# Two of the four query and key projections of the first half, moved from before the attention loop into its slots 0 and 1

### Which function is being tuned?

```python
def reference(tokens, ...):                       # tokens (4, 1024, 128) f32, 8 heads of 64
    x = tokens
    xn = layernorm(x)
    # layer 0: attention (only its forward output is used) and a gated channel mix, added to x
    t = xn * rsqrt(mean(xn * xn, -1) + eps) * rms_w
    gates = sigmoid(t @ w_gates)
    q, k, v = (einsum('bnd,hde->bhne', t, w) for w in (wq, wk, wv))
    attn = softmax(where(causal, q @ k.T * 64 ** -0.5, -max), -1)
    a = einsum('bhne,hed->bnd', (attn @ v) * gates, wo)
    prev = shift_rows_by_one(xn)                  # zeros in the first row
    xr, xk = mu_r * xn + (1 - mu_r) * prev, mu_k * xn + (1 - mu_k) * prev
    f = sigmoid(xr @ W_r.T) * (square(relu(xk @ W_k.T)) @ W_v.T)
    x = x + a + f
    # layer 1: a gated delta-rule recurrence over the rows (4 heads of 32) and a GELU
    # feed-forward 128 -> 512 -> 128 with binarised weights, added to x
    xn = layernorm(x)
    return x + delta_rule(xn, W_in, W_ctrl, b_ctrl, w_q, w_k, w_v, W_out, b_out, ramp) + gelu_ffn(xn, w1, b1, w2, b2)
```

### What does the change do?

The projections of pairs two and three, counted from 0, of the first half (`project(0, 2)`, `project(0, 3)` with their copies) leave the prelude. They run in slots 0 and 1 of the loop, both in banks 6 and 7, where they had banks 0 to 3 in turn. TensorE's product `k0` moves from slot 1 to 3, ScalarE's and VectorE's `relu0` from 2 to 4, the three sigmoid steps that begin at `er0` from 3 to 5. The mix `mixed(0)` on VectorE moves from the prelude into slot 1. The waits that stood before the loop are replaced by ones at the single uses.

```diff
--- before.py
+++ after.py
@@ -412,11 +412,21 @@
             return 4 + h if s else 6
 
 
-        QUAD = {"k0": 1, "relu0": 2, "er0": 3, "turn1": 5, "turned1": 6, "v2_0": 9, "fo0": 9, "eg1": 10, "values1": 7,
+        QUAD = {"k0": 3, "relu0": 4, "er0": 5, "mixed0": 1, "turn1": 5, "turned1": 6, "v2_0": 9, "fo0": 9, "eg1": 10, "values1": 7,
                 "values1b": 14, "mixed1": 13, "sign": 14, "alpha": 14, "G1": 13, "ramp": 16, "k1": 19, "relu1": 20, "er1": 21,
                 "v2_1": 22, "fo1": 23}
 
         PROJECT_AT = (25, 27, 29, 31)
+
+        FIRST_PROJECT_AT = (0, 1)
+
+
+        def first_projection(half, pair):
+            return half == 0 and pair >= 2
+
+
+        def projection_bank(half, pair):
+            return 6 if half or first_projection(half, pair) else 2 * (pair % 2)
 
         BINARISED_AT = (33, 35)
 
@@ -770,7 +780,7 @@
             def place_q(half, pair):
                 nth = half * PAIRS + pair
                 tiles = slice(half * 4, half * 4 + 4)
-                at = (2 * (nth % 2) if half == 0 else 6)
+                at = projection_bank(half, pair)
                 act.wait_ge(S("q_projected"), nth + 1)
                 act.activation(Qp[:, tiles, pair, :], bank(at).rearrange("p (t n) -> p t n", t=4), ACT.Copy, scale=SCALE).then_inc(S("q_placed"), 1)
 
@@ -1014,14 +1024,14 @@
             even_values(0)
             turned_w3()
             even_values(1)
-            place_q(0, 2)
-            place_q(0, 3)
             for step in range(3):
                 sigmoid_step(eg[:, 0, :], 0, step)
 
 
             def extras(k):
                 quad_slot(k)
+                if k in FIRST_PROJECT_AT:
+                    place_q(0, 2 + FIRST_PROJECT_AT.index(k))
                 if k in PROJECT_AT:
                     place_q(1, PROJECT_AT.index(k))
                 if k in BINARISED_AT:
@@ -1118,6 +1128,8 @@
             def hidden(i):
                 pe.wait_ge(S("xrk_ready"), i + 1)
                 pe.wait_ge(S("w3T_ready"), 1)
+                pe.wait_ge(S("q_placed"), PAIRS)
+                pe.wait_ge(S("k_placed"), PAIRS)
                 pe.wait_ge(S("V_even"), 2 * i + 2)
                 if i:
                     pe.wait_ge(S("R_ready"), 2)
@@ -1178,10 +1190,13 @@
 
             def project(half, pair):
                 nth = half * PAIRS + pair
-                at = 2 * (nth % 2) if half == 0 else 6
-                if half == 0 and pair >= 2:
-                    pe.wait_ge(S("q_placed"), nth - 1)
-                    pe.wait_ge(S("k_placed"), nth - 1)
+                at = projection_bank(half, pair)
+                if half == 0 and pair == 2:
+                    pe.wait_ge(S("V_even"), 2)
+                    pe.wait_ge(S("V_odd"), 2)
+                if half == 0 and pair == 3:
+                    pe.wait_ge(S("q_placed"), nth)
+                    pe.wait_ge(S("k_placed"), nth)
                 if half == 1:
                     if pair == 0:
                         pe.wait_ge(S("R_ready"), 3)
@@ -1577,17 +1592,16 @@
             pe.wait_ge(S("wv_loaded"), 32)
             for t in range(4):
                 values(0, t)
-            project(0, 2)
-            project(0, 3)
             gates(0)
-            pe.wait_ge(S("V_even"), 2)
-            pe.wait_ge(S("V_odd"), 2)
             pe.wait_ge(S("causal_set"), 3)
             pe.wait_ge(S("wo_loaded"), 16)
 
 
             def turn_part(p, hh, part):
                 pe.wait_ge(S("exp_done"), 2 * p + hh + 1)
+                if p == 0 and hh == 0:
+                    pe.wait_ge(S("V_even"), 1)
+                    pe.wait_ge(S("z_ready"), 1)
                 if hh:
                     pe.wait_ge(S("PTa_copied"), parts_before(p) + part + 1)
                 elif part and narrow(p - 1):
@@ -1606,6 +1620,9 @@
                     pe.wait_ge(S("exp_done"), 2 * p)
                 elif p >= 2:
                     pe.wait_ge(S("exp_done"), 2 * (p - 1))
+                if tile == 0:
+                    pe.wait_ge(S("q_placed"), pair + 1)
+                    pe.wait_ge(S("k_placed"), pair + 1)
                 if tile == NARROW // PAIRS:
                     pe.wait_ge(S("q_placed"), PAIRS + pair + 1)
                     pe.wait_ge(S("k_placed"), PAIRS + pair + 1)
@@ -1671,6 +1688,8 @@
 
             def extras(k):
                 quad_slot(k)
+                if k in FIRST_PROJECT_AT:
+                    project(0, 2 + FIRST_PROJECT_AT.index(k))
                 if k in PROJECT_AT:
                     project(1, PROJECT_AT.index(k))
                 if k in BINARISED_AT:
@@ -1678,8 +1697,6 @@
                 front_slot(k)
 
 
-            pe.wait_ge(S("q_placed"), PAIRS)
-            pe.wait_ge(S("k_placed"), PAIRS)
             for p in range(SLOTS):
                 for those in scores_in(p):
                     scores(those)
@@ -1837,8 +1854,9 @@
                     clamp_gates(1)
                 if k == QUAD["values1"] + 1:
                     odd_values(2)
-                if k == QUAD["mixed1"]:
-                    mixed(1)
+                for i in range(2):
+                    if k == QUAD[f"mixed{i}"]:
+                        mixed(i)
                 if k == QUAD["values1b"] + 1:
                     odd_values(3)
                 if k == QUAD["alpha"]:
@@ -2200,10 +2218,7 @@
             odd_values(0)
             normalise(1)
             odd_values(1)
-            place_k(0, 2)
-            place_k(0, 3)
             clamp_gates(0)
-            mixed(0)
             gate_weights(0)
 
 
@@ -2243,6 +2258,8 @@
 
             def extras(k):
                 quad_slot(k)
+                if k in FIRST_PROJECT_AT:
+                    place_k(0, 2 + FIRST_PROJECT_AT.index(k))
                 if k in PROJECT_AT:
                     place_k(1, PROJECT_AT.index(k))
                 front_slot(k)
```

### What does the profiler show before the change?

One profiled execution on the slowest core, in us unless ns is written; L12 is line 12 of the kernel. 1 busy time (PEld: TensorE's weight loads), 2 busy tenths in 40 slices (PEclk: granted clock), 3 DMA queues, 4 the chain that ended last, 5 costly groups with the idle time before them and its releaser, 6 DMA issues.

```text
span 293.9 us, 6590 instructions; the slowest of 8 cores (291.7 to 293.9 us)
## 1 busy us (share of the span) xinstructions
PE 252.1 (86%) x2597; PEld 177.4 (60%) x2597; DVE 189.1 (64%) x460; ACT 141.1 (48%) x325; POOL 65.1 (22%) x69
## 2 busy tenths in 40 slices
PE   0898789899988899998999999987987989997864
PEld 0345455465644665675677767666775455997743
DVE  4665566946644574779775489977466774685353
ACT  2142735647443655577455544447352178645111
POOL 1120120001991000846131000040024000620600
PEclk9999999999999999999999999999999699999955
DMA  5737000000000000000000000000000000000001
GB/s 136 212 44 210 3 1 0 2 0 2 0 2 0 0 4 0 2 0 2 0 3 2 3 0 3 2 0 2 0 2 2 2 1 0 2 0 4 3 2 36
DMA packets 9694, 5.10 MB, mean 17 GB/s; under 512 B 5184, under 2 KB 9152, under 8 KB 9664
## 3 DMA queue, kind: packets, MB, share of 16 engines
q1 hardware_dynamic: 9664, 4.68, 6.5%
HBM read 4.42 MB, written 0.26 MB: 16 GB/s over the span
## 4 chain that ended last, share of the span: by engine, by line
PE 69%; DVE 14%; ACT 11%; issue 4%; DMA 1%; POOL 0%; ACTq 0%; DVEq 0%
PE ps_all L1616 11%; PE ps_all L1636 11%; PE ps_all L1599 8%; PE ps_all L1195 6%; PE ps_all L1361 5%; PE ps_all L1248 3%; ACT PT L1037 3%; PE ps_all L1437 3%; PE ps_all L1146 2%; ACT Pbuf L1046 2%; PE ps_all L1667 2%; PE ps_all L1623 2%; PE ps_all L1651 2%; PE ps_all L1350 1%; PE ps_all L1274 1%
## 5 line engine op out<-in xcount | busy, mean ns | idle before, releaser
L2241 DVE TENSOR_REDUCE nb<-ps_all 128x1 f32<-128x128 f32 (+7 forms) x64 | 45.4, 752 | 22.0 <-PE ps_all L1623 21.8
L1636 PE MATMUL ps_all<-PT,V 128*64 128x128 f32 x576 | 38.5, 277 | 11.3 <-ACT PT L1037 11.0
L1037 ACT ACTIVATE PT<-ps_all 128x384 f32<-128x384 f32 (+3 forms) x48 | 21.9, 488 | 54.2 <-PE ps_all L1599 54.2
L1046 ACT ACTIVATE Pbuf<-ps_all,nb 128x128 f32<-128x128 f32 (+7 forms) x64 | 46.8, 742 | 1.7 <-DVE nb L2241 1.6
L1599 PE MATMUL ps_all<-ident,Pbuf 128*128 128x128 f32 x288 | 43.9, 279 | 1.7 <-ACT Pbuf L1046 1.0
L1636 PEld LDWEIGHTS ps_all<-PT,V 128*64 128x64 f32 x576 | 31.4, 136 | 18.4 <-issue 17.5
L2122 DVE COPY PT<-ps_all 128x384 f32<-128x384 f32 (+3 forms) x48 | 25.2, 552 | 25.7 <-PE ps_all L1599 25.4
L1616 PE MATMUL ps_all<-K,Qp 64*128 64x512 f32 (+3 forms) x192 | 39.6, 517 | 0.1
L1599 PEld LDWEIGHTS ps_all<-ident,Pbuf 128*128 128x128 f32 x288 | 31.1, 140 | 7.6 <-issue 5.0
L1616 PEld LDWEIGHTS ps_all<-K,Qp 64*128 64x128 f32 x192 | 15.9, 185 | 15.1 <-issue 13.8
L1437 PEld LDWEIGHTS ps_all<-St,Qp 128*128 128x128 f32 x62 | 11.1, 216 | 8.3 <-DVE St L2069 5.3
(11 more groups left out here) (254 smaller groups left out, 459.3 us busy)
## 6 DMA issues: line engine op xcount, KB each, us to landing
taps<-taps_dram SPq DMA_DIRECT2D x1, 768.0 KB, 6.1
X<-in_L_attn_tokens_dram SPq DMA_DIRECT2D x2, 256.0 KB, 3.7
hT<-in_L_ffn_w_dram SPq DMA_DIRECT2D x2, 256.0 KB, 3.9
Tt<-unit_dram SPq DMA_DIRECT2D x2, 256.0 KB, 8.3
wq_sb<-in_L_attn_wq_dram SPq DMA_DIRECT2D x1, 256.0 KB, 3.9
wk_sb<-in_L_attn_wk_dram SPq DMA_DIRECT2D x1, 256.0 KB, 5.4
kqT<-in_L_attn_wv_dram SPq DMA_DIRECT2D x1, 256.0 KB, 3.5
wo_sb<-in_L_attn_wo_dram SPq DMA_DIRECT2D x1, 256.0 KB, 5.4
```

Source lines behind the costliest of these rows:

```text
L1037: act.activation(turned_weights(p, 1)[:, first * P:last * P], turn_bank(part)[:, 0:(last - first) * P], ACT.Copy).then_inc(S("PTb_copied"), 1)
L1046: act.activation(weights_of(p, hh)[:, 0:W], heads_banks(p, hh)[:, 0:W], ACT.Exp, bias=nb[:, u:u + 1], accum_out=rs[:, u:u + 1]).then_inc(S ...
L1636: ins = pe.matmul(bank(5)[64 * hh:64 * hh + 64, pair * P:(pair + 1) * P], V[:, j, (2 * pair + hh) * E:(2 * pair + hh + 1) * E], turned_wei ...
L2241: v.tensor_reduce(nb[:, u:u + 1], heads_banks(p, hh)[:, 0:W], AX.X, ALU.max, negate=True).then_inc(S("max_ready"), 1)
```

### How long did it take before?

| | before |
|---|---|
| median of 3 runs, us | 296.4 (295.8 to 296.6) |
| profiled execution, us | 295.99 |
| its span, us (slowest core; all 291.7 to 293.9) | 293.9 |
| PE busy | 252.1 us, 86% |
| DVE busy | 189.1 us, 64% |
| ACT busy | 141.1 us, 48% |
| POOL busy | 65.1 us, 22% |
| chain that ended last | PE 69%, DVE 14%, ACT 11%, issue 4% |
| granted TensorE clock, by core | 0.961 to 0.975 |

### What did the forecast say?

The prediction took TensorE to bound this stretch. Its terms, -0.15 + 0.5 us less some 0.1 us of slack, gave about +0.2 us, carried to the end: 296.6 us, range 295.4 to 297.7 us.

### Faster or slower?

Change in run time: +0.25%.

The kernel takes 297.12 us with the change (median of 22 runs, 296.04 to 297.64) and 296.1 us before it (22 runs, 295.22 to 297.26). The ratio is 1.0025, with a 95% interval of 1.0013 to 1.0037: about 0.7 us slower. The profiled executions have spans of 294.2 us (after) and 293.9 us (before), and this pair doesn't show the whole loss; it is read stretch by stretch.

The account below looks back on a forecast made before the run.

Parts of the forecast that it names:

- The projections' gain: Slots 0 and 1: moved projections cover the 0.95 us exponential wait, a new 0.8 us wait replaces it; gain 0.15 us.
- The late turned x: Slot 6: a 0.64 us sigmoid step ahead of ScalarE's copy of turned x delays TensorE by 0.4 to 0.6 us.
- The slower way that was named: First four steps: VectorE and ScalarE queues cost each 0.3 to 0.4 us, 297.8 us; slower by over 0.3% given 0.24.

### Why was the prediction nearly right, and which steps fell short?

The forecast was +0.2 us, 296.6 us in a range of 295.4 to 297.7 us, and within 0.3% as the likeliest outcome; measured are 297.12 us, +0.25%, with an interval of 0.13% to 0.37%. That the time fell into the range is in part luck: the loss was over three times the sum's, and the range was wide enough to hold a term, the clock, that the sum didn't have. The main cause of the loss is a single order on ScalarE: with the relu branch two slots on, a sigmoid step of 0.64 us stands ahead of the copy of the turned x, and TensorE, which waited 0.58 us for that copy before, waits 1.10 us. With the copy put ahead of the step and nothing else changed the kernel took 295.92 us, ratio 0.9992 (0.9981 to 1.0003) to before, where the change has 1.0025 (1.0013 to 1.0037).

**The projections' gain: right in mechanism and size.** The forecast was that 3.4 us of projections leave the prelude and return in slots 0 and 1, and that they only cover the 0.95 us wait for the first exponential. It put a new wait of 0.8 us for VectorE's copy of k, as both moved projections share one pair of banks, and a net gain of 0.15 us. The trace has a wait of 0.77 us, and the stretch from VectorE's copy of the last value tile to the second quad's transposes is 0.18 us shorter (12.33 to 12.15 us). With the second k in a bank of its own that stretch falls to 11.15 us, which shows that the shared bank, and not VectorE's list, took the gain back.

**The late turned x: right in mechanism, undersized.** The forecast gave it 0.4 to 0.6 us less 0.1 us of slack. It cost 0.66 us (3.80 to 4.46 us from transposes to values) with no slack. 0.52 us is the longer wait, 1.10 less 0.58. The other 0.14 us is a step the forecast left out; 0.13 us of it stayed when the sigmoid step was taken out of the way. By the trace it is the relu copy, which now ends just ahead of the transposes of x and so releases their bank later; no run tests this alone. The Trainium skill, "ScalarE: Activation LUTs" ("What ACT_TABLE_LOAD costs"), puts an ACTIVATE with immediate scale and bias at 186 ns + 0.833 ns per element, which makes an estimated 0.61 us for 512; the trace agrees: the steps here took 0.63 to 0.65 us and the copies 0.60 us.

**The clock: missing from the sum.** The forecast carried +0.2 us to the end at one TensorE speed. After the change four of eight cores ran the second quad's values and the scores behind them at 1.2 GHz for 3.4 us, right behind a step in which TensorE waited 0.52 us for a copy of weights and 1.10 us for the turned x; the stretch from the values to the channel mix's last product took 6.74 to 6.84 us on them, 5.24 us on the other four. Before, two of eight cores had such a drop right behind the wait for the first exponential, at 1.6 us each. Over the timed runs about 3 of 8 cores had a mean granted clock of 0.967 or less before the change, 4.7 with it, and 2.5 with the copy put ahead of the sigmoid step. With one more product inside the 1.10 us wait no core of the profile dropped at the values, and the kernel took 296.33 us, ratio 1.0017 (1.0004 to 1.0029), although it did more work. Yet 4.7 of 8 cores still had the lower mean clock, and only one core of that profile reached the values at a time at which the changed kernel had dropped, so the product isn't shown to prevent the drop. The Trainium skill, "TensorE: Matmul & The Clock Gate" (Part 1, "What's actually happening"), says that activity releases the throttle and that the clock has only two states. Every stretch in these records has a granted clock of 1.00 or 0.50, in agreement; figures between, such as 0.79, are means over windows.

**The slower way that was named didn't happen.** It was that copies, mix and relu queue up ahead of maxima and weight copies and each of the first four steps loses 0.3 to 0.4 us. Up to the second quad's transposes nothing of it shows: that stretch is 12.15 us on all eight cores after the change.

What stays open is how the loss divides. The clean path gives 0.48 us of it. The median grew by some 0.7 us (by the ratio), the mean of the core spans by 0.8 to 1.0 us (292.8 to 293.0 us in the two later series of the kernel before, 293.78 us with the change). The rest agrees with more and costlier clock drops, but no run varies the clock alone; with the copy put ahead of the sigmoid step the mean fell by 1.06 us, of which the stretch from the transposes to the values gives 0.53 us. The same 1.10 us wait brought no drop when the second k had a bank of its own and everything lay 1.0 us earlier. The traces offer a reason that no run tests: in the changed kernel the four cores that dropped reached the values 22.84 to 23.08 us after the clock's rise in the prelude, the four others after 21.63 to 22.79 us, and with the bank of its own all eight after 20.82 to 22.02 us.

### What carries over to other kernels?

Work moved into slots of an engine that waits gains only what its own hand-over doesn't take back: here the wait for the first piece's copy (0.77 us) replaced the wait that was to be filled (0.95 us), and a bank of its own for the second piece's k made the stretch 1.0 us shorter. When a side branch moves by some slots, look at each in-order engine for what it now stands in front of; here swapping two instructions of ScalarE in one slot gave back the whole loss. And judge a filled gap on TensorE by the clock too: the relu branch moved alone left slots 0 and 1 thin, all eight cores fell to half clock, and the kernel took 300.02 us, 3.8 us more than before. When a profile is to show that a clock drop went away, look at more than the count of cores: check that some of them reach the place at the same time after the clock's rise as those that dropped.

### What did the runs show of the hardware that wasn't expected?

The cores of one execution differ in their clock: of the eight with the change, running the same instructions, two stayed at 2.4 GHz until the last 15 us and six dropped twice before that, four of them first at the second quad's values (37 us) and two first at 205 us, and all six again at 228 to 229 us. The cores lined up by the time from the clock's rise in the prelude to those values: without a drop until the last stretch 21.63 and 22.02 us, dropping at 205 us 22.75 and 22.79 us, dropping at the values 22.84 to 23.08 us. That is one execution; no other profile had four cores in the last group. A stretch at half clock cost 1.5 to 1.6 us where TensorE bounds the kernel (5.24 to 6.8 us, 12.33 to 13.93 us). What stands in a stretch of short, waiting steps can matter for more than its own length: with the projections and the mix's product absent from slots 0 and 1, the granted clock there was 0.50 to 0.71 on every core from 29 to 33 us, while in the changed kernel it was 1.00.
